# Batches times a matrix and its square on one core: seven block products per pair in place of eight, and groups of two batches

### What does this kernel compute?

```python
def layer0(x, adj, alpha, w, d, fc_w, fc_b):       # x: 16 x 512 x 128, adj: 512 x 512
    h = einsum('bnd,ed->bne', x, fc_w) + fc_b
    g = sigmoid(alpha)[:, None]
    w_eff = w * clip(d, 0, 1) @ w.T
    for _ in range(8):
        ax = einsum('nm,bmd->bnd', adj, h)
        h = h + (g * 0.5 * (ax - h) + h @ w_eff - h + x) / 8
    return h

x = layernorm(x + layer0(x, adj, ...))
# layer1: x scaled by row sums of adj and of a softmax, seven of them side by side, times W, plus b
out = layernorm(x + layer1(x, adj, ...))
```

### Which lines change?

From the third pair of batches on, x·M and x·M² of a pair are made together. The pair's x (two batches of 512 nodes) is taken as 2 x 2 blocks, batch by half of the nodes, and M and M² as 2 x 2 blocks of 256 x 256; seven products of block sums (stage Y, steps 0 to 6, six matmuls each) replace the eight plain block products, that is 42 matmuls of 512 columns in place of 48. GpSimd makes the sums of the blocks of x (px, ps) for every pair, and those of M and M² (ts, tf) once at the start; ACT and GpSimd split them. DVE adds the seven results up in SBUF (`full`), ACT takes the high part of the four finished blocks (Yh) and GpSimd the low part (Yl). The first two pairs are still made by y1 and y2. All groups now have two batches, so that O1 and O2 work on 256 columns throughout. The low part of U moves from GpSimd to DVE (stage Ul). Buffers are laid out anew (four slots for x, three for xT; M for the setup is loaded into them), and `ORDER` is written anew as a whole.

```diff
-    GB = 4
-    SIZES = (2, 4, 4, 4, 2)
+    GB = 2
+    SIZES = (GB,) * (B // GB)
+    RING = 4
+    TRING = 3
+    PLAIN = 4
...
# ORDER, one stretch of it around a group
+                 ("Y@PE+DVE", 3, 4), ("Y@PE+DVE", 3, 5), ("R@DVE", 5, 3), ("Y@PE+DVE", 3, 6), ("O1@PE+DVE", 2, 0),
+                 ("Ul", 2, 0), ("O1@PE+DVE", 2, 1), ("ss2@DVE", 1, 3), ("O1@PE+DVE", 2, 2), ("Ul", 2, 1),
+                 ("O1@PE+DVE", 2, 3), ("Ul", 2, 2), ("Ul", 2, 3), ("out@DVE", 1, 2), ("O2", 2, 0), ("O2", 2, 1),
...
# GpSimd
+            def pair_x(p):
+                a = 2 * p % RING
+                x11, x12, x21, x22 = x_in[:, a, 0, :], x_in[:, a, 1, :], x_in[:, a + 1, 0, :], x_in[:, a + 1, 1, :]
+                pool.wait_ge(px_high, 2 * (p - PLAIN // 2) + 1)
+                nc.gpsimd.tensor_tensor(x_ops[1][:, X11:X12 + 1, :], x_in[:, a, :, :], f32(x_ops[0][:, X11:X12 + 1, :]),
+                                        ALU.subtract).then_inc(px_low, 1)
...
+                nc.gpsimd.tensor_tensor(x22, x21, x22, ALU.add).then_inc(px_sum, 1)
+                nc.gpsimd.tensor_tensor(x21, x11, x21, ALU.subtract).then_inc(px_sum, 1)
...
-            def outer1(g, t):
-                pool.wait_ge(u_high, NT * g + t + 1)
...
-                nc.gpsimd.tensor_tensor(U[1][:, t, columns], flat(Z1[:, t, z, :]), f32(U[0][:, t, columns]),
-                                        ALU.subtract).then_inc(u_low, 1)
+            def seven_low(p, c):
+                slot, b, mh = RESULTS[c]
+                nodes = slice(mh * HALF, (mh + 1) * HALF)
+                pool.wait_ge(y_high7, made7(p, c + 1))
+                for i in range(2):
+                    last = nc.gpsimd.tensor_tensor(y12T[1][:, b, i, nodes], full[:, slot, i, :],
+                                                   f32(y12T[0][:, b, i, nodes]), ALU.subtract)
+                last.then_inc(y_low7, 1)
...
# VectorE
+            def seven(p, step):
...
+                if step == 1:
+                    dve.wait_ge(y_snap, p - PLAIN // 2 + 1)
+                    if 2 * p > PLAIN:
+                        dve.wait_ge(y_low7, made7(p - 1, 4))
+                    v.tensor_tensor(full[:, 1, :, :], bank, full[:, 0, :, :], ALU.add).then_inc(left_drained, 2)
+                elif step == 2:
+                    v.tensor_tensor(full[:, 0, :, :], bank, full[:, 0, :, :], ALU.add).then_inc(left_drained, 1)
...
+            def u_split(g, t):
+                dve.wait_ge(u_high, NT * g + t + 1)
+                v.tensor_tensor(U[1][:, t, 0:GB * D], flat(Z1[:, t, :, :]), f32(U[0][:, t, 0:GB * D]),
+                                ALU.subtract).then_inc(u_low, 1)
...
# TensorE
+            def seven(p, step):
+                x_at, j, row, column = ((X11, None, 0, 0), (XS2, T2, 0, 0), (X12, None, 1, 0), (XS1, T1, 0, 0),
+                                        (XS3, T3, 0, 0), (XS4, None, 1, 1), (X22, T4, 0, 0))[step]
...
+                bank = halves(left[left_at[("Y", p, step)] % 2][:, :])
+                for kt in range(2):
+                    weights = [part[:, x_at, kt * D:(kt + 1) * D] for part in x_ops]
+                    moving = ([part[:, 2 * row + kt, column, :, :] for part in pair12] if j is None
+                              else [part[:, j, kt, :, :] for part in sums12])
+                    last = three(pe, bank, weights, moving, kt == 0, kt == 1)
+                last.then_inc(left_made, 1)
...
             def inner(n, t):
...
+                if n < PLAIN and t == 0:
                     pe.wait_ge(left_drained, left_at[("y2", n)] + 1)
+                elif n >= PLAIN and (t == 0 or t == 2 and n % 2 == 0):
+                    pe.wait_ge(y_low7, made7(n // 2, 4 if n % 2 else 1 + t))
```

More of the change, by code:

```diff
@@ L57, in graph_resnorm_kernel @@
         identdt = sb("identdt", [P, P])
-        TA = [[sb(f"A{k}T_{part}", [P, NT, N], F32R) for part in ("hi", "lo")] for k in (1, 2, 3)]
+        pair12 = [sb(f"A12T_{part}", [P, NT, 2, 2, HALF], F32R) for part in ("hi", "lo")]
+        sums12 = [sb(f"sums_{part}", [P, 4, 2, 2, HALF], F32R) for part in ("hi", "lo")]
+        A3T = [sb(f"A3T_{part}", [P, NT, N], F32R) for part in ("hi", "lo")]
+        TA = [[part[:, :, :, k, :] for part in pair12] for k in range(2)]
         RC = [sb(f"R_{part}", [P, I3, J3 * D], F32R) for part in ("hi", "lo")]
@@ L72, in graph_resnorm_kernel @@
         a2 = sb("a2", [P, NT])
[L74 to L79, removed]
+        x_in = sb("x_in", [P, RING, 2, 2 * D])
+        xt_in = sb("xt_in", [P, TRING, N])
+        x_ops = [sb(f"x_{part}", [P, 7, 2 * D], F32R) for part in ("hi", "lo")]
+        xs = [part[:, 0:4, :].rearrange("p (n a) c -> p n (a c)", n=2).rearrange("p n (t d) -> p n t d", t=NT)
+              for part in x_ops]
+        y0T = [sb(f"y0T_{part}", [P, 2, N], F32R) for part in ("hi", "lo")]
+        y12T = [sb(f"y12T_{part}", [P, 2, 2, N], F32R) for part in ("hi", "lo")]
+        yT = [y0T] + [[part[:, :, i, :] for part in y12T] for i in range(2)]
+        full = sb("full", [P, 4, 2, HALF])
+        Z01 = sb("Z01", [P, 2, NT, GB, D])
+        Z0, Z1 = Z01[:, 0, :, :, :], Z01[:, 1, :, :, :]
         Z2 = [sb(f"Z2_{part}", [P, NT, GB * D + NV], F32R) for part in ("hi", "lo")]
         U = [sb(f"U_{part}", [P, NT, GB * D + NV], F32R) for part in ("hi", "lo")]
-        hs = sb("hs", [P, 4, GB, D])
-        h = hs[:, 0:2, :, :]
-        sq = hs[:, 2:4, :, :]
+        late = sb("late", [P, NT + 6, GB, D])
+        h = late[:, 0:NT, :, :]
+        sq = late[:, NT:NT + 2, :, :]
         hT = [sb(f"hT_{part}", [P, 2, GB, D], F32R) for part in ("hi", "lo")]
-        late = sb("late", [P, 4, GB, D])
-        res = late[:, 0:2, :, :]
-        outb = late[:, 2:4, :, :]
+        res = late[:, NT + 2:NT + 4, :, :]
+        outb = late[:, NT + 4:NT + 6, :, :]
         adapt = [sb(f"adapt{i}", [P, 2, 2, D]) for i in range(2)]
@@ L127, in graph_resnorm_kernel @@
         zrec = sb("zrec", [P, NT])
[L128 to L136, removed]
+        slots = late[:, :, :, :].rearrange("p s b d -> p (s b) d")
         CU = slots[:, 0:3, :]
         CP = slots[:, 3:STEPS + 4, :]
+        idle = slots[:, 12:16, :].rearrange("p s d -> p (s d)")
+        prob = slots[:, 12:20, :].rearrange("p (k s) d -> p k (s d)", k=2)
+        relu = slots[:, 8:12, :].rearrange("p s d -> p (s d)")
+        A = [x_in[:, 2 + t, :, :].rearrange("p a c -> p (a c)") if t < 2 else xt_in[:, t - 1, :] for t in range(NT)]
+        AT = full[:, :, :, :].rearrange("p t m n -> p t (m n)")
+        Vrow = adapt[1][0:I3 * NV, :, :, :].rearrange("k m b d -> k (m b d)")
+        Vrow0 = adapt[1][0:2 * NV, :, :, :].rearrange("k m b d -> k (m b d)")
         C1_SLOTS, C2_SLOTS = slots[:, 0:5:4, :], slots[:, 1:6:4, :]
@@ L196, in graph_resnorm_kernel @@
         L = G - 1
[L197 to L209, removed]
[3 rows of a table removed]
-                 ("splitx", 4), ("wpa",), ("softe", 0), ("R", 2, 0), ("R", 2, 1), ("softn", 0), ("soft", 1),
-                 ("y1", 3), ("y2", 3), ("softe", 1), ("splitxT", 3), ("R", 2, 2), ("softn", 1), ("soft", 2),
[52 rows of a table removed]
-                 ("out@ACT+SP", 3, 3), ("out@SP", 4, 0), ("T@PE", 4, 3), ("W", 4, 1, 0), ("ss1@DVE", 4, 3),
[4 rows of a table removed]
-                 ("out", 4, 2), ("nr2", 4, 3), ("out", 4, 3)]
@@ L305, in earlier, with halves, scaled_block, block_of @@
             return max((o for o in range(q) if places_of(*divmod(o, NT)) & mine), default=None)
-        def slots_of(g):
-            return slice(FIRST_SLOT[g], FIRST_SLOT[g] + SIZES[g])
         def columns_of(g):
-            return slice(FIRST_SLOT[g] * D, (FIRST_SLOT[g] + SIZES[g]) * D + (0 if g else NV))
+            return slice(0, GB * D + (0 if g else NV))
+        RESULTS = ((0, 0, 0), (3, 1, 1), (2, 0, 1), (1, 1, 0))
+        def halves(row):
+            return row.rearrange("p (m n) -> p m n", m=2)
+        def scaled_block(kt, mt):
+            return [pair[mt // 2][:, kt, mt % 2 * P:mt % 2 * P + P] for pair in (Z2, U)]
+        def block_of(j):
+            kh, mh = {T1: (0, 0), T2: (1, 1), T3: (0, 1), T4: (1, 0)}[j]
+            return full[:, 2 * kh:2 * kh + 2, mh, :]
+        def made7(p, count):
+            return 4 * (p - PLAIN // 2) + count
         def last_unit(g, u):
@@ L374, in _ @@
             for n in (2, 3):
+                sp.wait_ge(a_low, n - 1)
                 load_x(n)
+            for n in (1, 2):
+                sp.wait_ge(a_low, n + 2)
                 load_xT(n)
@@ L384, in next_x, with next_pair @@
             def next_x(n):
-                if n - 2 + GB < B and n >= 2:
-                    load_x(n - 2 + GB)
+                if n >= 2:
+                    load_x(n + 2)
+            def next_pair(p):
+                for n in (2 * p + 2, 2 * p + 3):
+                    if n < B:
+                        load_x(n)
             def next_xT(n):
-                if n - 1 + GB < B and n >= 1:
-                    load_xT(n - 1 + GB)
+                if n + TRING < B:
```

(135 more changed lines are left out.)

247 lines of the change are left out of this document (189 added, 58 removed), and 152 rows, old and new, of the table ORDER.

### What does the profiler show before the change?

How to read it: one execution, slowest core, us unless ns; L and a number is a source line. 1 busy time by engine, 2 the same in 40 slices (tenths; PEclk the granted TensorE clock), 3 DMA queues, 4 the chain that set the end, 5 groups by cost and what they waited for, 6 DMA issues and landing times.

```text
span 395.2 us, 6010 instructions
## 1 busy us (share of the span) xinstructions
PE 384.1 (97%) x2057; PEld 340.0 (86%) x2057; DVE 233.8 (59%) x696; ACT 179.5 (45%) x518; POOL 143.9 (36%) x161
## 2 busy tenths in 40 slices
PE   8999999999999999999999999999999999999981
PEld 4788979899989888898999888899998889899981
DVE  6966434453645885656455425477554346768796
ACT  4814422443354453353554225354544244545686
POOL 1332212331562575155155334124543541123522
PEclk9999999999999999999999999999999999999997
DMA  7900201010010000002022002010100000000111
GB/s 248 282 2 27 97 12 53 2 53 2 27 53 2 2 14 13 27 29 81 1 79 82 0 2 68 12 55 0 55 1 8 21 0 28 27 2 27 31 53 53
DMA packets 16373, 16.10 MB, mean 41 GB/s; under 512 B 1564, under 2 KB 11036, under 8 KB 16344
## 3 DMA queue, kind: packets, MB, share of 16 engines
q1 hardware_dynamic: 16056, 15.40, 12.4%
q10 hardware_dynamic: 288, 0.33, 0.2%
HBM read 11.53 MB, written 4.19 MB: 40 GB/s over the span
## 4 chain that ended last, share of the span: by engine, by line
PE 95%; DVE 2%; ACT 1%; issue 1%; DVEq 0%
PE left L323 15%; PE left L321 15%; PE left L322 15%; PE right_pair L321 9%; PE right_pair L323 9%; PE right_pair L322 9%; PE wide L321 4%; PE wide L323 4%; PE wide L322 4%; PE tail L323 2%; PE tail L322 2%; PE tail L321 2%; PE turn L1275 2%; PE wide L1074 1%; ACT late L615 1%
## 5 line engine op out<-in xcount | busy, mean ns | idle before, releaser
L697 POOL TENSOR_TENSOR adapt<-adapt 128x256 f32<-128x256 f32 x32 | 23.6, 739 | 83.2 <-ACT adapt L571 83.1
L668 POOL TENSOR_TENSOR y0T_lo<-xt_in,y0T_hi 128x512 fp32r<-128x512 f32 x16 | 20.8, 1297 | 51.6 <-ACT y0T_hi L502 51.6
L518 ACT ACTIVATE Z_hi<-right_pair 128x128 fp32r<-128x128 f32 x64 | 17.5, 273 | 39.5 <-PE right_pair L323 39.3
L675 POOL TENSOR_TENSOR U_lo<-Z,U_hi 128x512 fp32r<-128x512 f32 (+1 forms) x20 | 21.3, 1077 | 35.4 <-ACT U_hi L526 35.4
L657 POOL TENSOR_TENSOR x_lo<-x_in,x_hi 128x512 fp32r<-128x512 f32 x14 | 18.2, 1297 | 40.5 <-ACT x_hi L495 40.5
L571 ACT ACTIVATE adapt<-tail,a 128x256 f32<-128x256 f32 x60 | 25.0, 469 | 12.4 <-PE tail L323 12.3
L321 PE MATMUL left<-U_hi,A3T_hi 128*128 128x512 f32 (+2 forms) x80 | 28.5, 356 | 0.0
L903 DVE TENSOR_TENSOR y2T_lo<-left,y2T_hi 128x512 fp32r<-128x512 f32 x16 | 11.1, 692 | 29.0 <-ACT y2T_hi L507 29.0
L323 PE MATMUL left<-U_hi,A3T_lo 128*128 128x512 f32 (+2 forms) x80 | 28.1, 351 | 0.0
L323 PE MATMUL left<-Z_hi,A3T_lo 128*128 128x512 f32 (+2 forms) x80 | 28.0, 349 | 0.0
L321 PE MATMUL left<-Z_hi,A3T_hi 128*128 128x512 f32 (+2 forms) x80 | 27.9, 349 | 0.0
(11 more groups left out here) (271 smaller groups left out, 1212.9 us busy)
## 6 DMA issues: line engine op xcount, KB each, us to landing
xt_in<-in_xT SPq DMA_DIRECT2D x16, 256.0 KB, 2.9
x_in<-in_x SPq DMA_DIRECT2D x15, 256.0 KB, 3.3
out<-late SPq DMA_DIRECT2D x12, 256.0 KB, 2.4
Z<-in_adjT SPq DMA_DIRECT2D x4, 256.0 KB, 4.1
late<-in_adjP SPq DMA_DIRECT2D x4, 256.0 KB, 5.7
out<-late SPq DMA_DIRECT2D x8, 128.0 KB, 1.8
x_in<-in_x ACTq DMA_DIRECT2D x1, 256.0 KB, 3.2
gi_row<-in_alphaB SPq DMA_DIRECT2D x1, 256.0 KB, 5.0
```

What stands on the lines that cost most here:

```text
L668: nc.gpsimd.tensor_tensor(yT[0][1][:, n % 2, :], xt_in[:, n % GB, :], f32(yT[0][0][:, n % 2, :]), ALU.subtract).then_inc(xts_low, 1)
L675: nc.gpsimd.tensor_tensor(U[1][:, t, columns], flat(Z1[:, t, z, :]), f32(U[0][:, t, columns]), ALU.subtract).then_inc(u_low, 1)
L697: nc.gpsimd.tensor_tensor(parts[:, 0, :, :], parts[:, 0, :, :], parts[:, 1, :, :], ALU.add).then_inc(adapt_sum, 1)
```

### How long did it take before?

| what | value |
|---|---|
| time, median of three runs | 397.18 us (396.75 to 397.25) |
| the profiled execution's own time | 396.97 us |
| its span in the profile | 395.2 us |
| granted TensorE clock, mean | 0.993 |
| PE busy | 384.1 us (97%), 2057 matmuls |
| DVE busy | 233.8 us (59%) |
| ACT busy | 179.5 us (45%) |
| POOL busy | 143.9 us (36%) |
| chain of work that ended last, by engine | PE 95%, DVE 2%, ACT 1%, issue 1% |

### Faster or slower?

The kernel now needs 1.2% more time.

The kernel after the change takes 401.72 us (median of four runs, 401.53 to 401.82) against 396.97 us for the kernel before on the same chip: the ratio is 1.0121, with a 95% interval of 1.0104 to 1.0139. It is 4.75 us slower.

The account below looks back on a forecast made before the run. TensorE was taken to set the time, busy for all 70 us of the window from 130 to 200 us. The sum was 397.2 - 7.1 (issue) + 3.5 (new waits), rounded to 393.5 us, between 388.5 and 400.

Parts of the forecast that it names:

- The saving from the seventh product: In Y, 36 fewer matmuls save 8.3 us; halved widths in O1 and O2 cost 1.2 us; issue gains 7.1 us.
- The wait at the start of O2: Between O1 and O2: 1.6 us chain, 1.06 us covered, leaving 0.4 to 0.5 us per group, 3 to 4 us.
- No more than 1 us for late results: More small instructions on DVE and POOL, both with about 24 us or more free of 70, add at most 1 us.
- The strongest way to the other side: DVE, ACT, GpSimd queues lag from Y product to R; TensorE waits 10 us more, about 403 us; slower: chance 0.23.

### Why was the prediction wrong?

The forecast was 393.5 us, between 388.5 and 400, faster with a chance of 0.69. Measured were 401.72 us, 1.2% slower.

**The main cause.** O2 now follows O1 directly in all eight groups, and TensorE waits there for U. The chain from O1 over DVE, ACT and DVE to O2 takes 1.70 us, while O2 has 1.06 us of matmuls of its own to do meanwhile. TensorE lost 6.2 us there in eight groups, against 0.1 us before. With O2 reading a constant matrix in place of U in seven groups, and everything else kept, the time was 397.41 us: 4.3 of the 4.75 us lost were back. These 4.75 us are what a saving left over: the matmuls took 7.3 us less, the gaps between them (the distance between two starts, less what it is in an undisturbed row) 11.4 us more, of which O2's are about half, and the end behind the last matmul 0.8 us more.

The size of the groups alone does not make this wait. In the kernel before, other stages' matmuls stood between O1 and O2 in all five groups, and its two groups of two batches waited there 0.1 us at most. Nor would a group of four cover the chain by itself: in the third group of the kernel before it took 3.16 us, against 2.1 us of O2's own matmuls. The new order has eight such hand-overs in place of five and nothing between the two stages.

**The saving from the seventh product: right.** The forecast put 36 matmuls at 8.3 us, less 1.2 us for halving the columns of O1 and O2. The traces show 7.3 us less of matmul time, and with the eighth product put back as wasted work the kernel took 410.93 us, 9.2 us more. This gain was real; it was spent elsewhere.

**The wait at the start of O2: right in mechanism, too small.** The forecast was 0.4 to 0.5 us in each of eight groups, 3 to 4 us, because the new order puts O2 right behind O1. Measured were 0.63 us in five groups and 0.8 to 1.1 us in three, 6.2 us. The chain itself was nearly as estimated (1.70 us against 1.6 us). What was left out: a matmul that waited is followed by the next only after 0.22 to 0.23 us in place of 0.12, and behind the last wait of a group that adds 0.1 us to the chain; and in three groups DVE made blocks of U while GpSimd was at work on SBUF too, and took up to 0.97 us for one in place of 0.42 us.

**"No more than 1 us for late results": the step that failed.** It was argued from the idle time of DVE and GpSimd, 24 us or more of a window of 70 us, and the sum, which put both kinds of wait at 3.5 us, gave it next to nothing. The gaps in front of the other stages grew by about 5 us (W 2.2, O1 0.9, R 0.8, T 0.5, start and Y 0.8), and the end behind the last matmul by 0.8 us. With the 2 to 3 us by which the wait at O2 was too small, that is the distance from 393.5 to 401.72 us. Idle time in an engine's queue did not tell here how soon a given instruction got its turn. The Trainium skill, page "Perfetto Trace Analysis", section Identifying the Most-Contended Engine, says that occupancy is a fair measure of how close VectorE, ScalarE and GpSimd are to their peak but that matmul busy share is not one for TensorE. For TensorE this trace agrees: PE is 96% busy in a kernel with twice the gaps of one that is 97% busy. For the turn of one instruction GpSimd's share told nothing: with the low part of U moved back to it, it was 54% busy, and one block of U still stood behind other work until TensorE had waited 8.9 us; that kernel took 439.0 us.

**The strongest way to the other side: not what happened.** It had the chain from the Y products through the additions and splits to R hold TensorE up, for 10 us at 1.5 us per pair in seven pairs (the change has six such pairs). The gaps in front of R grew by 0.8 us in all. With that element-wise work cut to a sixteenth of its columns (21 us less on DVE, 25 us less on GpSimd) the time was 401.84 us, the same as with it. That the result lies near the 403 us named there is chance.

**Can the wait be covered?** Two rearrangements that keep all arithmetic did not gain. With the seventh Y product moved between O1 and O2 in six groups the waits there vanished and others appeared in front of O1 (3.8 us in place of 1.0) and R (3.4 in place of 1.4): 403.16 us. With the first two blocks of O2 interleaved the gaps at O2 shrank by 1.1 us, and those in front of the transposes grew by 2.2 us: 403.32 us.

**What stays open.** Apart from the seventh product the change costs about 14 us (by the kernel with the wasted product). How much of that is the size of the groups and how much the new order was not taken apart: neither groups of two with the eight plain products were run, nor the new groups with another stage between O1 and O2 as in the kernel before (only the seventh Y product was tried in that place). Of the gaps in front of W, O1, R and T, which grew by 4.4 us, only the sizes are read, none was taken away by itself. How much of it comes from DVE and GpSimd getting in each other's way (the last section) was not taken apart. Nor was the wait at O2 shown to be avoidable in this kernel without another in its place.

### What carries over to other kernels?

Before a change that puts a stage right behind the one that feeds it, write down for each such hand-over the length of the chain through the other engines and the matmuls that stand ready to cover it: here 1.70 us against 1.06 us. Smaller groups mean more hand-overs to cover (eight here, five before), and the chain shrinks less than the matmuls: from 512 to 256 columns the distance between matmul starts fell from 0.230 to 0.117 us, an addition on DVE from 0.69 to 0.42 us, a high part on ACT from 0.63 to 0.42 us. Work that is moved over one wait may already cover another, as in both rearrangements tried here. A busy share, of TensorE or of the engines that serve it, did not show this; the distances between matmul starts did.

### What did the runs show of the hardware?

- A wait costs TensorE more than its length. In the kernel after, a 256-column matmul follows the last by 0.118 us in a row; the one behind a matmul that waited follows by 0.22 us (259.18 to 259.40). The timeline of the weight loads there:

```profile
258.60 0.19 PEld L471 LDWEIGHTS left<-U_hi,A3T_hi 128*128 128x128 f32 x1 [0.35 <-DVE U_lo L1187]
...
259.18 0.19 PEld L471 LDWEIGHTS left<-U_hi,A3T_hi 128*128 128x128 f32 x1 [0.15 <-DVE U_lo L1187]
...
259.40 0.19 PEld L473 LDWEIGHTS left<-U_hi,A3T_lo 128*128 128x128 f32 x1
```

  The load starts together with its matmul, though its weights (M³) were there long before; in a row, a load starts with the matmul ahead of its own (the one at 259.40). The kernel puts the wait for U ahead of the load and its matmul, and the rows have it at the load. The Trainium skill, page "TensorE: Matmul & The Clock Gate", section Architectural detail: the array is 16× 32×32, not 1× 128×128, says that the queue can pull weight loads ahead of matmuls in flight. The trace agrees for matmuls that do not wait; the load that carries a wait starts no sooner than its matmul. Whether a wait on the matmul alone would spare these 0.1 us was not run.
- DVE and GpSimd slow each other. The low part of U, whose two inputs lie in SBUF, takes DVE 0.42 us where GpSimd is idle (20 of 32 blocks). In the group of batches 2 and 3 GpSimd was making the low parts of results, and of three blocks two took 0.92 and 0.97 us (timeline of DVE and GpSimd, kernel after):

```profile
127.37 3.37 POOL L924 TENSOR_TENSOR y12T_lo<-full,y12T_hi 128x256 fp32r<-128x256 f32 x4 [5.33 <-ACT y12T_hi L692]
127.42 0.97 DVE L1187 TENSOR_TENSOR U_lo<-Z,U_hi 128x256 fp32r<-128x256 f32 x1
128.32 0.42 DVE L1215 TENSOR_TENSOR Z<-left,Z 128x256 f32<-128x256 f32 x1
128.66 1.49 DVE L1187 TENSOR_TENSOR U_lo<-Z,U_hi 128x256 fp32r<-128x256 f32 x2
```

  The addition at 128.32, with one input in PSUM, keeps its 0.42 us. The Trainium skill, page "SBUF — State Buffer", section SBUF: two separate sides, says that a DVE instruction with two SBUF inputs and a GpSimd instruction that reads SBUF take a shared pair of ports in turn, the later one blocked for the whole of the other. The trace agrees: the block from 127.42 ends 0.28 us after GpSimd's first part (127.37 to 128.11, 0.74 us), and GpSimd's three other parts, each begun while DVE had a block of U at work, took 0.91 to 0.92 us. Over all DVE instructions with two inputs in SBUF the time above their undisturbed median grew from 12.5 us before to 21.7 us after, with GpSimd busy 213.4 us in place of 143.9 us; how much of the 21.7 us reached the end was not measured by itself.
- The profile's own count of what PE waited for at U is 1.7 us, that of PEld 4.7 us, and the distances between starts give 6.6 us at O2: a matmul counts as busy for 0.28 us where the next could start after 0.12 us, and the first matmul after a wait for 0.39 us.
